# Causal masks of 64 columns, and the stores of the context sums issued by GpSimd instead of SyncE

## The chip, the cores and the metric

The kernel runs on one core of a Trainium2 chip. The core has a matrix engine (TensorE, PE in the rows; its weight loads are PEld), a vector engine (VectorE, DVE), an activation engine (ScalarE, ACT), GpSimd (POOL) and SyncE (SP), which here only issues DMAs. The engines run their own instruction streams and wait for each other by semaphores. TensorE writes to PSUM; the working memory is SBUF. The metric is the device time of one execution in microseconds.

## The reference

The input x is 4 sequences of 1024 tokens of 128 floats. Four blocks follow each other, each as x = x + layernorm(block(layernorm(x))). What matters here is the first, causal attention with 16 heads of 8 columns:

```python
logits = jnp.einsum('bhqd,bhkd->bhqk', q, k) * scale
causal_mask = jnp.triu(jnp.ones((T, T), dtype=bool), k=1)
neg = -jnp.finfo(logits.dtype).max
logits = jnp.where(causal_mask, neg, logits)
attn = _softmax(logits, axis=-1)
out = jnp.einsum('bhqk,bhkd->bhqd', attn, v)
```

The second block is a mixture of 16 experts (two of them per token) with a shared one, the third an attention with 16 heads of 8 columns and no mask, over all 1024 tokens, the fourth a chain of three low-rank corrected linear pairs with GELU.

## The kernel before

**The two attentions.** Both are written by the same functions for an object `at` (`at1` causal, `at2` not). The 64 heads (4 sequences of 16) go in 32 pairs; the two heads of a pair lie in the two halves of the partitions, rows 0 to 63 and 64 to 127, and their matmuls use the two halves of the array's rows. Q and K are split into bf16 parts (`scr`, in device memory) and loaded for each pair by SyncE into one of four buffers `Qop`, `Kop`.

A pair needs two passes over its logits. The first (`maxima`, L1102, tile `wide`) makes logits with the queries on the partitions; VectorE reduces them to a negated maximum per query (L901, `negm`). GpSimd splits these maxima into three bf16 parts (`split_maxima`, L542 to L548), TensorE turns them (L1112), ScalarE copies them out (`mst`, L665), and SyncE loads them as three more rows into `Qop` (`load_maxima`, L413). The second pass (`scores`, L1134, tile `bank`) makes the logits with the keys on the partitions, the maximum already subtracted; ScalarE takes the exponential (L677, `Pr`), and TensorE weighs the values with it (`weigh`, L1156, `Vop`), in four column groups (two parities of query tiles, two heads) that gather in one PSUM bank `pv`, 9 of 32 rows each: 8 sums and the denominator.

**Order on TensorE.** It is written out for all pairs. For every key tile `kt` of a pair `p`, two stretches follow each other: scores of one head beside maxima of the other head of pair `p + 2` (`side_by_side`), then half of the weighing of tile `kt - 1`. In the causal attention each stretch holds one score block and one maxima block on the diagonal.

**The mask.** `masked` (L1083) adds -3e38 to the 128 columns of a diagonal block by two more matmuls into the same place in PSUM: a stationary identity (`identb`, or `identx` with its halves swapped) of 64 rows and 128 columns, and the mask as the moving operand, half of it at a time. The half of the keys that lies in the head's own rows is taken with `identb`, the other with `identx`; one covers 128 columns, the other 64, as the triangle reaches. `identx` and the swapped masks are made at the start by VectorE (L798, L800) from a second load of the constants with their halves swapped (`swapped`, L623).

**From the sums to the projection.** When a pair is weighed, ScalarE copies `pv` to `cst` (`take_sums`, L685), which happens in the next pair behind its first key tile. SyncE then stores the four groups of 9 rows to `ctxT` in device memory (L443, four DMAs), standing in its queue behind the twelve loads for the pair four later (`load_pair`, L402, L404) and ahead of the loads of the next maxima (L413). GpSimd, which runs a hardware loop over groups of four pairs, copies the values for the pair four later (`stage`, L534; it waits for the copy of the sums), and once in four pairs loads the denominators of the group before (`sums_in`, L560, 32 KB), which VectorE inverts (L907) and GpSimd stores (`reciprocals_out`, L564). Behind the last group VectorE inverts the last denominators, and only then begins with the projection of the first half (`project_norm`, L930), which also needs its sums and reciprocals loaded (`project_load`, L432, L433). At the end SyncE issues these loads before the stores of the last pair.

The rest (layer norms, experts, the last block) is not touched by the diff.

Of the kernel before, what the change touches and what calls it, by code (L numbers as in the profile page):

```python
# [64 lines left out]
def stack_kernel(nc, A, out):  # L65
    ctx = ExitStack()
    with ctx:
# [18 lines left out]
        swapped = sb("swapped", [P, 3 * P])  # L86
        identx = sb("identx", [P, P], bf16)
        masks = sb("masks", [P, 2, 2, P], bf16)
# [146 lines left out]
        class Attention:  # L235
            def __init__(s, name, causal, scr, ctxT, rden):
# [48 lines left out]
                s.ctx_stored = [signal(f"{name}_ctx_stored{u}", 4 * 16, 16) for u in range(2)]  # L285
# [78 lines left out]
        def _(sp):  # L364
# [71 lines left out]
            def attention_dma(sp, at, parts_stored, pj):  # L436
                def store(it, u):
                    p = it * RING + u
                    sp.wait_ge(at.ctx_evac.handle, at.ctx_evac.at(p, 1))
                    for k in range(4):  # L440
                        par, a = k // 2, k % 2
                        dst = at.ctxT[bass.ds(p * 2 + a, 1)].rearrange("h d (j q i) -> (h d) q j i", q=2, i=P)[:, par]
                        sp.dma_start(dst, cst[u % 2][32 * k:32 * k + DH + 1, :].rearrange("r (j i) -> r j i", i=P))\  # L443
                            .then_inc(at.ctx_stored[u % 2].handle, 16)

                sp.wait_ge(parts_stored.handle, parts_stored.at(ROUNDS, 0))
                load_maxima(sp, at, 0, 0, 0)
                for it in range(PAIRS // RING - 1):
                    for u in range(RING):
                        load_maxima(sp, at, it * RING + u + 1, (u + 1) % RING, (u + 1) % 2)  # L450
                        load_pair(sp, at, it + 1, u)
                        store(it, u)
                for u in range(RING):
# [6 lines left out]
                    store(PAIRS // RING - 1, u)  # L460
# [36 lines left out]
        def _(pool):  # L497
# [30 lines left out]
            def stage_values(pool, at, evac):  # L528

                pool.wait_ge(evac.handle, evac.at(ROUNDS, 0))  # L530
                def stage(it, u):
                    p = it * RING + u
# [33 lines left out]
                def group(it, first=False, last=False):  # L566
                    for u in range(RING):
                        p = it * RING + u
                        if not (last and u == RING - 1):
                            split_maxima(p + 1, (u + 1) % 2)  # L570
                        if u == 2 and not first:
                            reciprocals_out(it - 1)
                        if not last:
                            stage(it + 1, u)
                        if u == 0 and not first:
                            sums_in(it - 1)

                for u in range(RING):
                    stage(0, u)
                split_maxima(0, 0)  # L580
                group(0, first=True)
                with pool.Fori(1, PAIRS // RING - 1) as it:
                    group(it)
                group(PAIRS // RING - 1, last=True)
# [35 lines left out]
        def _(act):  # L620
            act.dma_start(consts[:], A["consts"]).then_inc(early_in.handle, 16)
            for half in range(2):
                act.dma_start(swapped[HP * half:HP * (half + 1), :], A["consts"][HP * (1 - half):HP * (2 - half), 0:3 * P])\  # L623
                    .then_inc(early_in.handle, 16)
# [167 lines left out]
        def _(dve):  # L792
            dve.memset(mean_mat[:], 1.0 / D)
            dve.memset(eps_col[:], EPS)
            dve.wait_ge(early_in.handle, 13 * 16)
            dve.tensor_copy(ident[:], consts[:, CI:CI + P])
            dve.tensor_copy(identb[:], consts[:, CI:CI + P])
            dve.tensor_copy(identx[:], swapped[:, CI:CI + P])  # L798
            for s, src in enumerate((consts, swapped)):
                dve.tensor_copy(masks[:, :, s, :], src[:, CM:CM + 2 * P].rearrange("p (m i) -> p m i", m=2))  # L800
# [246 lines left out]
        def _(pe):  # L1047
# [4 lines left out]
            pe.wait_ge(early_in.handle, 13 * 16)  # L1052
# [23 lines left out]
            def attention(at, beside={}):  # L1076
                def masked(out, kind, a):

                    rows = slice(HP * a, HP * (a + 1))
                    for s, eye in enumerate((identb, identx)):  # L1080
                        half = a ^ s
                        c = slice(HP * half, P) if kind == M_QK else slice(0, HP * (half + 1))
                        last = pe.matmul(out[:, c], eye[rows, :], masks[rows, kind, s, c], start=False, stop=s == 1)  # L1083
# [325 lines left out]
```

## Time and profile before

| | us |
|---|---|
| median of 3 timed runs (1819.58 to 1829.63) | 1822.01 |
| profiled execution, its own time | 1817.88 |
| profiled execution, span | 1816.3 |
| TensorE busy (weight loads) | 1497.2 (623.5) |
| VectorE busy | 1337.1 |
| ScalarE busy | 1164.8 |
| GpSimd busy | 170.0 |

A share of busy time is an average over stages with different limits, so the stages are read apart: the causal attention lies between some 116 and 574 us, the experts and their norms up to about 960, the second attention from some 1013 to 1611, the last block behind it. The chain of waits follows the work that ended last back to what released it; what it does not name costs nothing at that place. A matmul's row gives its start and a modelled duration that includes its way through the array, so the price of matmuls in a row is read from start to start, not from the durations.

### The profile page before, as it was taken

What the parts mean: (1) busy time and instruction counts of PE and PEld (TensorE: products, weight loads), DVE (VectorE), ACT (ScalarE), POOL (GpSimd) and SP (SyncE); (2) the same over time, 40 slices, a digit from 0 to 9 for tenths busy, and PEclk for the clock granted to TensorE, in tenths of its full rate; (3) what the DMA queues carried; (4) which work ended last, traced back from release to release, by engine and by line L of the source; (5) the groups of instructions that cost most, each with busy time, mean ns of one, the idle gap of its engine ahead of it and who ended that gap; (6) DMA issues with size and microseconds to landing.
All of it is one profiled execution on the core that took longest, in us unless ns stands there. A gap on an engine that the chain in (4) does not pass through costs nothing.

```text
span 1816.3 us, 37987 instructions
## 1 busy us (share of the span) xinstructions
PE 1497.2 (82%) x14368; PEld 623.5 (34%) x14376; DVE 1337.1 (74%) x1884; ACT 1164.8 (64%) x2355; POOL 170.0 (9%) x416
## 2 busy tenths in 40 slices
PE   3489999999996599549964799999999999956655
PEld 2245555555543344334431122222222222223423
DVE  3758888888870544664458899999999999626766
ACT  4338877877774322522231599999999999944343
POOL 4300100100010000210002000000000000000000
PEclk9669999999996699868986799999999999987878
DMA  4321111111112100040004011111110101030000
GB/s 97 137 73 39 39 37 36 39 38 37 37 25 53 47 1 1 10 70 25 0 0 68 12 25 31 26 30 29 27 31 25 33 24 33 8 86 12 24 0 23
DMA packets 104495, 62.99 MB, mean 35 GB/s; under 512 B 69600, under 2 KB 85168, under 8 KB 104336
## 3 DMA queue, kind: packets, MB, share of 16 engines
q1 hardware_dynamic: 100976, 57.46, 13.5%
q0 software_dynamic: 1616, 1.89, 0.4%
q8 instruction: 108, 1.77, 0.4%
q10 hardware_dynamic: 1744, 1.45, 0.4%
q14 instruction: 51, 0.42, 0.1%
HBM read 40.03 MB, written 19.92 MB: 33 GB/s over the span
## 4 chain that ended last, share of the span: by engine, by line
PE 52%; ACT 24%; DVE 13%; issue 7%; DMA 1%; ACTq 0%; SPq 0%; DVEq 0%; POOL 0%; POOLq 0%
ACT Pr L677 20%; PE bank L1156 15%; PE bank L1134 10%; PE bank L1285 4%; PE wide L1271 3%; PE bank L1271 3%; PE wide L1102 3%; DVE negm L901 3%; DVE st L818 2%; ACT cst L685 2%; DVE qk L884 2%; PE wide L1049 2%; PE bank L1083 1%; PE wide L1083 1%; DVE yl L836 1%
## 5 line engine op out<-in xcount | busy, mean ns | idle before, releaser
L901 DVE TENSOR_REDUCE negm<-wide 128x1 f32<-128x1024 f32 (+3 forms) x896 | 945.3, 1105 | 116.5 <-PE wide L1083 91.7
L677 ACT ACTIVATE Pr<-bank 128x512 f32<-128x512 f32 (+3 forms) x1792 | 893.9, 553 | 121.5 <-PE bank L1083 57.3
L1156 PE MATMUL bank<-Pr,Vop 128*32 128x256 f32 (+1 forms) x6912 | 549.6, 378 | 27.3 <-ACT cst L685 26.6
L1102 PE MATMUL wide<-Kop,Qop 48*128 48x512 bf16 (+3 forms) x1792 | 528.5, 373 | 47.3 <-DVE negm L901 39.9
L1134 PE MATMUL bank<-Qop,Kop 51*128 51x512 bf16 (+3 forms) x1984 | 542.7, 344 | 12.4 <-issue 6.7
L1134 PEld LDWEIGHTS bank<-Qop,Kop 51*128 51x128 bf16 x1984 | 139.4, 94 | 337.3 <-ACT Pr L677 261.5
L1156 PEld LDWEIGHTS bank<-Pr,Vop 128*32 128x32 f32 x6912 | 142.6, 108 | 273.9 <-ACT Pr L677 124.6
L1102 PEld LDWEIGHTS wide<-Kop,Qop 48*128 48x128 bf16 x1792 | 118.7, 94 | 91.3 <-DVE negm L901 66.4
L1049 PE MATMUL wide<-ident,xn 128*128 128x128 f32 x128 | 30.5, 424 | 106.5 <-DVE xn L836 106.5
L1083 PE MATMUL wide<-masks,identb 64*128 64x128 bf16 (+1 forms) x512 | 102.7, 210 | 0.0
L1083 PE MATMUL bank<-masks,identb 64*128 64x128 bf16 (+1 forms) x512 | 102.6, 207 | 0.0
L1083 PE MATMUL bank<-masks,identx 64*128 64x64 bf16 (+1 forms) x512 | 100.6, 202 | 0.0
L1083 PE MATMUL wide<-masks,identx 64*128 64x64 bf16 (+1 forms) x512 | 100.5, 205 | 0.0
L534 POOL COPY Vop<-Vs 128x128 f32 (+1 forms) x64 | 18.2, 290 | 823.5 <-ACT cst L685 823.5
L642 ACT ACTIVATE sd<-var,eps_col 128x16 f32<-128x16 f32 x16 | 4.9, 308 | 137.6 <-DVE var L828 137.6
L907 DVE RECIPROCAL rec<-den 128x64 f32<-128x64 f32 x16 | 8.7, 544 | 93.1 <-DMA den<-ctxT 93.1
L748 ACT ACTIVATE Pr<-wide 128x512 f32<-128x512 f32 (+1 forms) x36 | 21.5, 596 | 85.0 <-PE wide L1273 63.0
L748 ACT ACTIVATE Pr<-bank 128x512 f32<-128x512 f32 (+1 forms) x36 | 21.5, 596 | 82.1 <-PE wide L1273 64.2
L593 POOL TENSOR_TENSOR x<-x,yl 128x512 f32<-128x512 f32 x16 | 26.2, 1638 | 480.3 <-ACT yl L646 479.5
L1285 PE MATMUL bank<-Pr,wd 128*128 128x512 f32 x128 | 66.2, 599 | 2.5 <-DVE Pr L1008 2.5
L1073 PE MATMUL wide<-WT,Pr 128*128 128x128 f32 x128 | 23.3, 366 | 50.7 <-DVE Pr L930 50.7
L1006 DVE TENSOR_TENSOR Pr<-Pr,wide 128x512 f32<-128x512 f32 x32 | 22.0, 687 | 57.2 <-ACT Pr L748 57.2
(212 smaller groups left out, 1592.0 us busy)
## 6 DMA issues: line engine op xcount, KB each, us to landing
ctxT<-cst SPq DMA_DIRECT2D x256, 18.0 KB
scr_0q<-parts SPq DMA_DIRECT2D x4, 768.0 KB, 3.9
scr_0k<-parts SPq DMA_DIRECT2D x4, 768.0 KB, 5.3
Qop<-scr_0q SPq DMA_DIRECT2D x64, 48.0 KB
Kop<-scr_0k SPq DMA_DIRECT2D x64, 48.0 KB
scr_1q<-parts SPq DMA_DIRECT2D x64, 48.0 KB, 2.2
scr_1k<-parts SPq DMA_DIRECT2D x64, 48.0 KB, 2.3
Qop<-scr_1q SPq DMA_DIRECT2D x64, 48.0 KB
```

The costliest lines, as they stand in the source:

```text
L677: act.activation(by_head(Pr[kt % 4])[:, a, c:c + n], at.bank[e][:, 0:n], ACT.Exp)\
L685: act.activation(cst[p % 2][:], pv, ACT.Copy).then_inc(at.ctx_evac.handle, 1)
L748: act.activation(sil[n % 2][0:rows, :], bank[3 * (n % 2)][0:rows, :], ACT.Silu).then_inc(e_sil.handle, 1)
L818: dve.bn_stats(st[:, j, :], src(j)).then_inc(nm.chain.handle, 1)
L901: dve.tensor_reduce(negm[u % 2][:, heads[0]:heads[-1] + 1, qt], src, AX.X, ALU.max, negate=True)\
L1049: return pe.transpose(dst, src, ident[:])
L1083: last = pe.matmul(out[:, c], eye[rows, :], masks[rows, kind, s, c], start=False, stop=s == 1)
L1102: last = pe.matmul(w[:, 0:m], Qop[u][rows, tok(qt)], Kop[u][rows, c:c + m], start=True, stop=not diag)
L1134: last = pe.matmul(at.bank[e][:, c:c + n[par]], Kop[u][rows, tok(kt)], q, start=True, stop=not diag)
L1156: last = pe.matmul(pv[32 * k:32 * k + 32, lo * P:hi * P], Vop[u][:, kt, a, :], by_head(Pr[kt % 4])[:, a, c:c + (hi - lo) * P], start=kt == ...
L1271: pe.matmul(bank[o + i], w[:, 2 * q - 2:2 * q, :].rearrange("d e i -> d (e i)"), xT[:, cols(u)], start=True, stop=True)
L1285: pe.matmul(bank[6], wd[:, q - 1, :] if q else swd[:], h2[n % 2][0:rows, :], start=q == 0, stop=q == EP).then_inc(e_down.handle, 1)
```

## The change

*Masks.* `identb` and `identx` as stationary operands, and `masks` as the moving one, are replaced by `corner_eye` and `corner`. Every diagonal block is still masked by two matmuls, now of 64 columns each: the columns 0 to 63 and 64 to 127 of the block. The moving operand `corner` is one triangle of 64 by 64, in which one extra row is -3e38 throughout (the row that the triangle leaves empty); the stationary `corner_eye` sends each key (or query) of the half on the diagonal to its row of the triangle, and those of the half that is masked whole to the full row. The second load of the constants falls away, and so do the three copies made of it; VectorE now makes the two small tensors by 28 small operations ahead of the first layer norm.

*Stores.* The four DMAs per pair that store the sums are issued by GpSimd instead of SyncE, and GpSimd's loop over groups is written out pair by pair. Within a pair's turn GpSimd now splits the next maxima, then waits for the copy of the sums of the pair before, stores them, and then copies values.

```diff
-                    for s, eye in enumerate((identb, identx)):
-                        half = a ^ s
-                        c = slice(HP * half, P) if kind == M_QK else slice(0, HP * (half + 1))
-                        last = pe.matmul(out[:, c], eye[rows, :], masks[rows, kind, s, c], start=False, stop=s == 1)
+                    for g in range(2):
+                        last = pe.matmul(out[:, g * HP:(g + 1) * HP], corner_eye[rows, kind, g, :], corner[rows, kind, :],
+                                         start=False, stop=g == 1)
...
-            dve.wait_ge(early_in.handle, 13 * 16)
+            dve.wait_ge(early_in.handle, 11 * 16)
...
-            dve.tensor_copy(identx[:], swapped[:, CI:CI + P])
-            for s, src in enumerate((consts, swapped)):
-                dve.tensor_copy(masks[:, :, s, :], src[:, CM:CM + 2 * P].rearrange("p (m i) -> p m i", m=2))
+            for a in range(2):
+                r = slice(HP * a, HP * (a + 1))
+                eye = consts[r, CI + HP * a:CI + HP * (a + 1)]
+                for kind, whole, crossing in ((M_QK, HP - 1, 1), (M_KQ, 0, 0)):
+                    tri = consts[r, CM + P * kind + HP * a:CM + P * kind + HP * (a + 1)]
+                    one = eye[:, whole:whole + 1].to_broadcast([HP, HP])
+                    dve.scalar_tensor_tensor(corner[r, kind, :], one, NEG, tri, ALU.mult, ALU.add)
+                    for g in range(2):
+                        own = corner_eye[r, kind, g, g * HP:(g + 1) * HP]
+                        rest = slice(0, HP - 1) if whole else slice(1, HP)
+                        dve.tensor_copy(own[:, rest], eye[:, rest])
+                        dve.memset(own[:, whole:whole + 1], 0.0)
+                        other = corner_eye[r, kind, g, (1 - g) * HP:(2 - g) * HP]
+                        if g == crossing:
+                            dve.tensor_copy(other, one)
+                        else:
+                            dve.memset(other, 0.0)
...
-            for half in range(2):
-                act.dma_start(swapped[HP * half:HP * (half + 1), :], A["consts"][HP * (1 - half):HP * (2 - half), 0:3 * P])\
-                    .then_inc(early_in.handle, 16)
...
-                        store(it, u)
...
-                    store(PAIRS // RING - 1, u)
...
+                def store(p):
+
+                    pool.wait_ge(at.ctx_evac.handle, at.ctx_evac.at(p, 1))
+                    for k in range(4):
+                        par, a = k // 2, k % 2
+                        dst = at.ctxT[p * 2 + a].rearrange("d (j q i) -> d q j i", q=2, i=P)[:, par]
+                        pool.dma_start(dst, cst[p % 2][32 * k:32 * k + DH + 1, :].rearrange("r (j i) -> r j i", i=P))\
+                            .then_inc(at.ctx_stored[p % 2].handle, 16)
...
+                for p in range(PAIRS):
+                    it, u = divmod(p, RING)
+                    if p + 1 < PAIRS:
+                        split_maxima(p + 1, (p + 1) % 2)
+                    if p:
+                        store(p - 1)
+                        if p + RING - 1 < PAIRS:
+                            stage(p + RING - 1)
+                    if it and u == 1:
+                        sums_in(it - 1)
+                    if it and u == 3:
+                        reciprocals_out(it - 1)
+                store(PAIRS - 1)
```

TensorE, in the last key tile of a causal pair, before (`wide` is a maxima block, `bank` a score block, the sizes are rows by columns of the moving operand):

```order
L1102 MATMUL wide<-Kop,Qop 128x128
L1083 MATMUL wide<-masks,identb 128x128
L1083 MATMUL wide<-masks,identx 128x64
L1134 MATMUL bank<-Qop,Kop 128x128
L1083 MATMUL bank<-masks,identb 128x128
L1083 MATMUL bank<-masks,identx 128x64
L1102 MATMUL wide<-Kop,Qop 128x128
L1083 MATMUL wide<-masks,identb 128x64
L1083 MATMUL wide<-masks,identx 128x128
```

The same place now:

```order
L1106 MATMUL wide<-Kop,Qop 128x128
L1086 MATMUL wide<-corner,corner_eye 128x64 x2
L1138 MATMUL bank<-Qop,Kop 128x128
L1086 MATMUL bank<-corner,corner_eye 128x64 x2
L1106 MATMUL wide<-Kop,Qop 128x128
L1086 MATMUL wide<-corner,corner_eye 128x64 x2
```

Nothing has moved; each pair of 128 and 64 columns has become a pair of 64 and 64.

GpSimd, in the causal attention's loop, one turn with the store of the reciprocals, before (`mp` are the parts of the maxima, `Vop` the staged values):

```order
L542 TENSOR_TENSOR mp<-negm,nought 128x2x8 [waits at1_mT_ready]
L543 ISA
L544 TENSOR_TENSOR mrem<-negm,mp 128x16 [waits at1_m_split]
L545 TENSOR_TENSOR mp<-negm,mp 128x2x8
L547 REGISTER_ALU
L548 TENSOR_TENSOR mp<-mrem,mp 128x2x8 [waits at1_m_split]
L564 ISA [waits at1_den_rec]
L564 DMA rden<-rec 128x64
L533 REGISTER_ALU
L534 ISA [waits at1_ctx_evac]
L534 COPY Vop<-Vs 128x2x8x8
```

One turn now, with the load of the denominators (`ctxT<-cst` are the stores):

```order
L530 TENSOR_TENSOR mp<-negm,nought 128x2x8 [waits at1_mT_ready,at1_mx_done]
L532 TENSOR_TENSOR mrem<-negm,mp 128x16 [waits at1_m_split]
L533 TENSOR_TENSOR mp<-negm,mp 128x2x8
L536 TENSOR_TENSOR mp<-mrem,mp 128x2x8 [waits at1_m_split]
L560 DMA ctxT<-cst 36x1x128 [waits at1_ctx_evac]
L560 DMA ctxT<-cst 36x1x128 x3
L522 COPY Vop<-Vs 128x2x8x8 [waits at1_ctx_evac]
L548 DMA den<-ctxT 128x1x64 [waits at1_rec_stored,at1_ctx_stored1,at1_ctx_stored0]
```

The four stores stand between the splitting and the copy of the values, and wait for the copy of the sums first; the load of the denominators stands behind them.

## Rows read from the trace of the kernel before

**Rows 1.** Chain of waits over one period of the first attention, shares by line.
```profile
by line: PE bank L1156 40.8%; PE bank L1134 22.3%; ACT Pr L677 8.6%; PE wide L1102 8.0%; issue 6.4%; PE bank L1083 4.7%; ACT cst L685 4.6%; PE wide L1083 3.4%; PE bank L1112 1.2%
```

**Rows 2.** Stretches: length, then busy us (instructions) by engine, PEclk, DMA share, GB/s.
```profile
303.00:316.92 13.92, 13.25 (x210) 7.16 (x208) 11.59 (x13) 11.07 (x26) 1.75 (x6) 1.00 0.14 39
1106.76:1125.21 18.45, 18.02 (x195) 4.54 (x193) 18.29 (x17) 17.90 (x35) 1.75 (x6) 1.00 0.12 30
```

**Rows 3.** Chain in order of time, around 303 us: start, us, piece.
```profile
301.80 0.16 PE wide L1102
...
302.19 0.36 PE bank L1156 x8
...
303.00 1.10 ACT Pr L677 x3
...
305.69 0.64 PE bank L1156 x8
306.33 0.27 PE bank L1134
...
306.90 0.57 PE bank L1156 x8
```

**Rows 4.** Timeline of TensorE, 301.8 to 302 us: start, us, line, tiles.
```profile
301.80 0.22 PE L1083 MATMUL bank<-masks,identb 64*128 64x128 bf16 x1
301.85 0.19 PE L1083 MATMUL wide<-masks,identx 64*128 64x64 bf16 x1
301.86 0.19 PE L1083 MATMUL bank<-masks,identx 64*128 64x64 bf16 x1
301.88 0.22 PE L1134 MATMUL bank<-Qop,Kop 51*128 51x128 bf16 x1
...
301.97 0.21 PE L1083 MATMUL bank<-masks,identx 64*128 64x128 bf16 x1
```

**Rows 5.** Waits, 200 to 500 us: us in total, times, longest.
```profile
ACT Pr L677 <- PE bank L1083: 35.4, 108, 0.4
```

**Rows 6.** Timelines of GpSimd, SyncE and VectorE, 302 to 317 us.
```profile
306.66 0.62 POOL L560 DMA_DIRECT2D den<-ctxT  x1 [0.65 <-issue]
...
308.91 3.71 SPq L443 DMA_DIRECT2D ctxT<-cst  x4
...
316.50 0.54 DVE L907 RECIPROCAL rec<-den 128x64 f32<-128x64 f32 x1
```

**Rows 7.** Line 901, 1100 to 1500 us: count, duration ns min/median/max.
```profile
L901 DVE TENSOR_REDUCE negm<-wide x348: 1161/1215/1225, 1099.1 to 1499.6; 128x1 f32<-128x1024 f32 x174
```

**Rows 8.** Chain in order of time at the ends of both attentions.
```profile
577.06 6.49 DMA ctxT<-cst
...
584.11 2.15 DMA den<-ctxT
...
1613.65 5.10 DMA ctxT<-cst
```

**Rows 9.** Timelines of ScalarE at the ends of both attentions.
```profile
573.06 0.60 ACT L685 ACTIVATE cst<-bank 128x512 f32<-128x512 f32 x1 [0.51 <-PE bank L1156]
...
1610.42 0.60 ACT L685 ACTIVATE cst<-bank 128x512 f32<-128x512 f32 x1 [1.19 <-PE bank L1156]
```

**Rows 10.** Stretches at the end of the first attention (columns as rows 2).
```profile
580.00:582.00 2.00, 0.00 (x0) 0.00 (x0) 0.00 (x0) 0.00 (x0) 0.00 (x0) 0.50 0.98 232
582.00:584.00 2.00, 0.00 (x0) 0.00 (x0) 0.00 (x0) 0.00 (x0) 0.00 (x0) 0.50 0.06 14
```

**Rows 11.** Chain in order of time over the first 27 us.
```profile
8.66 10.12 DMA bqkv<-in_L_attn_b_qkv
...
19.18 0.14 DVE identx L798
19.31 0.41 DVE masks L800 x2
```

**Rows 12.** Timeline of ScalarE's queue at the start.
```profile
1.42 1.18 ACTq L623 DMA_DIRECT2D swapped<-in_consts  x2
```

More of the change, by code:

```diff
@@ L85, in stack_kernel @@
         consts = sb("consts", [P, 3 * P + EP * P + E + 2])
-        swapped = sb("swapped", [P, 3 * P])
-        identx = sb("identx", [P, P], bf16)
-        masks = sb("masks", [P, 2, 2, P], bf16)
+        corner = sb("corner", [P, 2, HP], bf16)
+        corner_eye = sb("corner_eye", [P, 2, 2, P], bf16)
         sel = sb("sel", [P, EP, P], bf16)
@@ L284, in __init__ @@
                 s.ctx_evac = signal(f"{name}_ctx_evac", 1, RING)
-                s.ctx_stored = [signal(f"{name}_ctx_stored{u}", 4 * 16, 16) for u in range(2)]
+                s.ctx_stored = [signal(f"{name}_ctx_stored{u}", 4 * 16) for u in range(2)]
                 s.den_in = signal(f"{name}_den_in", 16)
@@ L436, in attention_dma @@
             def attention_dma(sp, at, parts_stored, pj):
[L437 to L444, printed above, removed]
                 sp.wait_ge(parts_stored.handle, parts_stored.at(ROUNDS, 0))
@@ L530, in stage_values, with stage @@
                 pool.wait_ge(evac.handle, evac.at(ROUNDS, 0))
-                def stage(it, u):
-                    p = it * RING + u
+                def stage(p):
+                    u = p % RING
                     pool.wait_ge(at.ctx_evac.handle, at.ctx_evac.at(p, 1 - RING))
@@ L564, in reciprocals_out @@
                     pool.dma_start(spread(at.rden[heads(it)]), rec[:]).then_inc(at.rec_stored.handle, 16)
[L566 to L579, printed above, removed]
-                split_maxima(0, 0)
[L581 to L584, printed above, removed]
+                def store(p):
[5 more added lines that the diff above has]
+                            .then_inc(at.ctx_stored[p % 2].handle, 16)
+                for p in range(RING):
+                    stage(p)
+                split_maxima(0, 0)
+                for p in range(PAIRS):
[11 more added lines that the diff above has]
+                store(PAIRS - 1)
                 sums_in(PAIRS // RING - 1)
@@ L1049, in turn @@
                 return pe.transpose(dst, src, ident[:])
-            pe.wait_ge(early_in.handle, 13 * 16)
+            pe.wait_ge(early_in.handle, 11 * 16)
             pe.wait_ge(const_made.handle, 1)
```

## The prediction

> **What bounds the kernel now.** I read the chain of waits first, then the stretches by engine, then the timelines of the places that the diff touches. The first attention (causal, the only one with masks) repeats every 13.92 us: the chain comes back to the same piece at 303.00 and 316.92, and its 32 pairs make about 446 of the 1816.3 us. In that period the chain is TensorE's for about four fifths: L1156, L1134 and L1102, and both L1083 entries, the masks, 4.7% + 3.4% [rows 1]. TensorE is busy 13.25 of 13.92 us at the full granted clock (1.00, so 2.4 GHz), VectorE 11.59, ScalarE 11.07 [rows 2]. Only from 303.00 to 305.69 does the chain run through ScalarE (the first exponentials of a pair, then the copy of the sums); from there to the next 303.00 it is TensorE without a gap [rows 3]. The second attention has no mask. There VectorE is busy 18.29 of 18.45 us per pair [rows 2] and sets the pace, so a gain on TensorE or on a queue is worth nothing inside it. Last, the two ends of the attentions and the first 20 us, where the chain goes through DMAs.
>
> **1. The masks.** A pair has 16 phases, the stretches between two blocks of L1156. Each holds one masked score block and one masked maxima block, of different heads, in different halves of the array's rows. Such a mask was 128 + 64 columns in two matmuls, and becomes 64 + 64 in two; count of matmuls and of weight loads is unchanged. Price of 64 columns: in one half of the rows the starts 301.80 and 301.97 enclose a 128, a 64, a 128 and a 64 column matmul, 384 columns in 0.17 us, so 28 ns for 64; the one step behind a 64 column mask, 301.86 to 301.88, is as short. The other half runs beside it, 0.01 us apart [rows 4]. So two masks that shrink side by side give 27 ns, not 54. Whole phases say the same. That from 306.33 to 306.90 has 1088 columns in each half (by the code: 384 + 512 + 192 of scores, 512 + 384 + 192 of maxima) and takes 0.57 us; that from 301.80 to 302.19 has 640 and takes 0.39 [rows 3]: 448 columns for 0.18 us, 2.5 columns per ns, although the shorter one holds more weight loads. Columns set a phase, beside some 0.12 us that stays.
> So each phase loses 64 columns, 27 ns. Two of the 16 lie in ScalarE's 2.69 us, where TensorE waits anyway; 14 x 27 ns = 0.375 us a pair, x 32 = 12.0 us. From below the gain is bounded by 0 (price unchanged, rival B), from above by all 16 phases, 13.8 us. What comes late next: ScalarE waits 35.4 us in 300 for masked blocks [rows 5], and with 13.92 - 11.07 = 2.85 us idle a pair it can follow a period that is 0.4 shorter; VectorE has 2.33 us. For the maxima of the first two pairs, ahead of the loop, I take nothing.
>
> **2. The stores inside the attentions.** SyncE loses four issues a pair, 3.71 us in sum; the loads of the maxima queued behind them go out earlier [rows 6], but the period's chain names no DMA [rows 1], so nobody gains. GpSimd gets the four. Its nearest row is its own DMA of the denominators, 0.62 us [rows 6]; 4 x 0.62 = 2.5 us on top of 1.75 busy [rows 2] leaves two thirds of the period free. Queued behind the four stand: the copy of the values for the pair three later (no hurry); the splitting of the next maxima, which now stands ahead of the wait for the sums instead of behind it; and the issue for the denominators, which moves from 306.66 to some 309.2 and lands by 312, ahead of VectorE's reciprocal at 316.50 [rows 6]. Cost taken: 0. In the second attention, with 0.16 us of VectorE's slack, GpSimd's work must not slow VectorE: its 348 reductions over 400 us, beside which GpSimd works and issues now, last 1161 to 1225 ns [rows 7], so no row shows such a slowing. Taken: 0, with both ends in rival C.
>
> **3. The ends of the attentions.** VectorE takes the last reciprocal before it may start the projection, and that needs the last pair's stores. Before, SyncE issued them behind the projection's loads (by the code 2 MB in four DMAs), and the chain waits 6.49 us for the last (landing 583.55), then 2.15 for the denominators, to 586.26 [rows 8]. The sums lie in SBUF at 573.06 + 0.60 = 573.66 [rows 9]. From GpSimd: four issues to 576.1, and 2.15 to land (as the denominators do) make 578.3 if the stores get their turn among the loads. If they stand behind them all, 582.3 to 582.5: the DMA share is 0.98 up to 582 and 0.06 after [rows 10]. The denominators come some 2.7 us behind, and the projection cannot start before its loads are in, about 582.2. The start moves from about 586.7 to between 582.2 and 585.7, a gain of 1.0 to 4.5. I take 3.5, nearer the free end, as 72 KB share the engines with loads that already move. The second end: sums at 1610.42 + 0.60, last store landed at 1613.65 + 5.10 = 1618.75 [rows 8, 9]; by the same sum 1615.7 to 1617.6, gain 1.1 to 3.1, taken 2.0.
> A page speaks against that. The Trainium skill, "DMA: Bandwidth & Descriptors", section "Rules for kernel authors", says that spreading DMAs over several issuing engines brings no bandwidth, since all run on the same 16 engines, and saves only issue time. By it the stores would land with the loads, and the sum would be 3.4 us smaller; no row of before has two loaded queues at an attention's end to decide it.
>
> **4. The start.** Two loads of swapped constants go, 1.18 us of issue on ScalarE's queue [rows 12], and the last load of that queue gates everything: 10.12 us of chain [rows 11]. VectorE loses three copies, 0.14 + 0.41 us on the chain [rows 11], and gets 28 small operations (4 multiply-adds, 12 copies, 12 memsets). The nearest row, a copy of 128x128, took 0.14 on the chain; the pieces are a quarter of it in elements, so between 0.06 (an estimate, half of the row) and 0.14 each, 1.7 to 3.9 us. I take 0.09, 2.5 us. So 2.5 - 0.55 - 1.2 = +0.8; the ends are 1.7 - 0.55 - 1.2 = 0 and 3.9 - 0.55 - 0 = +3.4.
>
> **Sum.** -12.0 + 0 + 0.8 - 3.5 - 2.0 = -16.7 us. The profiled execution took 1817.88 us (span 1816.3): 1801.2. The three timed runs have their median 4.1 us above it (1822.0) and their lowest 1.7 above; I add 1.8 and predict 1803.
>
> **Rivals.**
> A. *ScalarE takes over within a pair.* Its waits for masked blocks are 35.4 us in 108 pieces, 0.33 each [rows 5], so its slack in a phase is small. If in half of the phases an exponential, not TensorE, is what the next L1156 block then waits for, half of the 12.0 goes: 1809. Against it: the chain shows no ScalarE piece between 305.69 and the next 303.00.
> B. *The number of masks sets the price, not their width*: weight loads or issue. Four 64 column matmuls in a row per half, each with its own weights, have no row in before. Then term 1 is 0, and 0.8 - 5.5 leaves 1815. Against it: the 64 column step of 0.02 us already contains the next weight load [rows 4]. The Trainium skill speaks for it: "TensorE: Matmul & The Clock Gate", section "Packing small matmuls — row/col tiling", says that weight loads overlap running matmuls only in another row group; by this the load for the second mask of the same half would stand open. The trace does not agree: 0.17 us for 384 columns with four loads in one half [rows 4] leaves 0.01 us for all of them.
> C. *Slower: GpSimd's issues hold VectorE up.* Place: the second attention, where VectorE's slack is 0.16 us a pair. If VectorE stood still for the four issues, 2.5 - 0.16 = 2.3 us x 32 = 75 us would come on top: about 1878. It outweighs all gains from 0.16 + 16.7 / 32 = 0.7 us a pair, 0.17 us for each store. In the first attention 2.33 us of slack hide nearly all. Against it: the narrow spread of the reductions [rows 7].
> D. *The ends move by the issue time alone* (stores land behind the loads, as the page above would have it): -1.0 and -1.1 instead of -5.5: 1806.4.
>
> **Chances.** Forecast (masks by width, ends move) 0.68; A 0.11; B 0.10; D 0.07; C 0.04. About 0.5%, 9 us, is what a measurement of this kernel can tell from no change; against 1822 faster means below 1813. Forecast: 0.66 of 0.68 below it; A 0.08 of 0.11; D 0.05 of 0.07; B 0.01, with 0.07 the same and 0.02 slower; C slower. Together faster 0.80, same 0.14, slower 0.06. The forecast's own range is 1797 to 1811 (masks 9 to 13.8, start 0 to 3.4, ends 2.1 to 7.6, runs 0 to 4 above the profile). The range given runs from 1795 to 1816: it takes in A, D and B and leaves C and the outer edges, under 0.2.
>
> **What would show it.** Step 1: the period of the first attention 13.5 to 13.6 us, all masks 64x64, their chain share down by a third, the period of 18.45 unchanged. If the period stays at 13.9 with starts more than 0.04 us apart, B is right; if ScalarE's pieces appear between the phases, A. Step 2: GpSimd's issues near 0.62 us, the reductions still at 1215 ns. Step 3: the last store landing by 5 us after the copy of the sums, not 10. Step 4: the first BATCH_NORM within 2 us of 20.7. The prediction is wrong if the time is above 1813, and its mechanism is wrong if it is below that with a period of 13.9.

## The result

The changed kernel takes 1813.93 us (median of 8 executions, 1812.02 to 1824.42), the kernel before 1826.28 (8 executions, 1819.58 to 1832.92). The ratio is 0.9943, 95% interval 0.9919 to 0.9967: faster by 0.57%, some 10 us (the two medians lie 12.35 us apart). The forecast was 1803, 19 us below the median then known; the time lies inside the range given, but it is above 1813, the line at which the prediction calls itself wrong, and a third to nearly half of the gain did not come. The profiled execution of the changed kernel took 1814.73 us (span 1812.9), only 3.15 less than the profiled one of before. That the profiled executions and the medians disagree is itself one of the findings.

One pair of the first attention and one of the second, after the change, as stretches (length, then busy us and instructions of PE, PEld, DVE, ACT, POOL, then PEclk, DMA share, GB/s):

```profile
303.47:317.07 13.60, 12.88 (x212) 7.04 (x208) 11.61 (x14) 11.07 (x27) 3.83 (x10) 1.00 0.15 41
1100.00:1118.45 18.45, 18.02 (x197) 4.54 (x193) 18.29 (x18) 17.90 (x35) 3.83 (x10) 1.00 0.12 29
```

Beside [rows 2]: the first period is 13.60 instead of 13.92 us, TensorE's busy time in it 12.88 instead of 13.25, GpSimd's 3.83 instead of 1.75. The second attention hasn't moved. The groups of the page that the change made (line, engine, tiles, count, busy us, mean ns, then the idle time ahead of them):

```profile
L560 POOL DMA_DIRECT2D ctxT<-cst x256 | 139.7, 558 | 167.2 <-ACT cst L676 165.7
L1086 PE MATMUL bank<-corner,corner_eye 64*128 64x64 bf16 x1024 | 110.5, 193 | 0.0
```

A store costs GpSimd 0.558 us; every mask is 64x64. Now three places where the forecast and the trace part. First the start, on VectorE's timeline and GpSimd's (start, us, line, tiles):

```profile
17.67 1.23 DVE L787 COPY ident<-consts 128x128 f32<-128x128 f32 x1 [16.66 <-DMA bqkv<-in_L_attn_b_qkv]
18.89 0.20 DVE L795 SCALAR_TENSOR_TENSOR corner<-consts 64x64 bf16<-64x64 f32 x1
21.03 0.69 DVE L806 CAST sel<-consts 128x1024 bf16<-128x1024 f32 x1
22.09 3.19 DVE L823 BATCH_NORM_STATS2 st<-x 128x6 f32 x16
```
```profile
16.93 1.83 POOL L506 MEMSET wgtp<- 128x2048 bf16 x1
18.68 0.14 POOL L507 MEMSET nought<- 128x16 f32 x1
```

The last constants come at 17.67 instead of 18.81, as forecast, but the first copy then lasts 1.23 us (0.29 before): it is through only when GpSimd's long memset is, at 18.8. The 28 small operations run from 18.89 to 21.03.

Second, the end of the first attention (all engines, start and us):

```profile
572.06 0.60 ACT L676 ACTIVATE cst<-bank 128x512 f32<-128x512 f32 x1 [0.51 <-PE bank L1160]
572.79 0.60 SPq L432 DMA_DIRECT2D Pr<-rden  x1
572.94 2.17 POOL L560 DMA_DIRECT2D ctxT<-cst  x4 [14.73 <-ACT cst L676]
582.24 0.60 POOL L548 DMA_DIRECT2D den<-ctxT  x1 [7.13 <-issue]
584.91 1.22 DVE L935 TENSOR_TENSOR Pr<-Pr 128x512 f32<-128x512 f32 x2
```

The stores are issued by 575.1, yet GpSimd sits 7.13 us until they have landed and it can ask for the denominators, at 582.24: each store lands 7.2 us after its issue. From the copy of the sums to the projection's first product it is 12.85 us (13.69 before). At the second end the copy starts at 1607.69, the denominators are asked for at 1616.80, the product starts at 1619.49: 11.80 us, 11.58 before. Stretches of the first end (columns as above):

```profile
578.00:580.00 2.00, 0.00 (x0) 0.00 (x0) 0.00 (x0) 0.00 (x0) 0.00 (x0) 0.50 1.06 260
580.00:582.00 2.00, 0.00 (x0) 0.00 (x0) 0.00 (x0) 0.00 (x0) 0.00 (x0) 0.50 0.37 101
```

The DMA engines are full to some point after 580, then the loads are in; the last store, issued at 574.55, lands at about 581.7, no sooner.

Third, the last two pairs of the first attention, which I had priced like the others. Stretches from one copy of the sums to the next, before, then after:

```profile
541.72:561.07 19.35, 18.26 (x154) 6.89 (x152) 0.00 (x0) 11.56 (x28) 0.00 (x0) 0.65 0.03 6
561.07:573.06 11.99, 11.20 (x141) 4.89 (x139) 0.00 (x0) 9.04 (x23) 0.00 (x0) 1.00 0.04 8
```
```profile
534.78:554.59 19.81, 18.93 (x151) 6.69 (x150) 0.00 (x0) 11.45 (x28) 2.17 (x4) 0.54 0.03 5
554.59:572.06 17.47, 17.41 (x142) 6.21 (x140) 0.00 (x0) 9.28 (x23) 2.71 (x5) 0.55 0.03 7
```

There are no maxima left to make (VectorE 0.00), TensorE has some 150 matmuls instead of 212, and the granted clock, 1.00 until then, is down to 0.54 and 0.55 on the mean (0.50 is 1.2 GHz, 1.00 is 2.4). Before, the profiled execution had it back for the whole last pair (1.00); after, it did not. The two pairs took 31.34 and 37.28 us: 5.94 of the gain gone at a place that the change hardly touches.

### The profile page after: what moved, and what is told of

The parts are those of the page before. It is cut to its first block and busy times, and to the rows that moved or that the text cites. A ratio compares the mean times of both kernels' runs of the same rounds, so it can differ in the third digit from the quotient of the medians.

```text
span 1812.9 us, 37664 instructions
## 1 busy us (share of the span) xinstructions
PE 1494.0 (82%) x14368; PEld 620.4 (34%) x14376; DVE 1335.2 (74%) x1909; ACT 1164.5 (64%) x2355; POOL 309.9 (17%) x672
## 5 line engine op out<-in xcount | busy, mean ns | idle before, releaser
L560 POOL DMA_DIRECT2D ctxT<-cst x256 | 139.7, 558 | 167.2 <-ACT cst L676 165.7
L530 POOL TENSOR_TENSOR mp<-negm,nought 128x16 bf16<-128x16 f32 x64 | 13.8, 215 | 723.1 <-DVE negm L906 723.1
L1086 PE MATMUL bank<-corner,corner_eye 64*128 64x64 bf16 x1024 | 110.5, 193 | 0.0
L1086 PE MATMUL wide<-corner,corner_eye 64*128 64x64 bf16 x1024 | 110.0, 193 | 0.0
L1086 PEld LDWEIGHTS bank<-corner,corner_eye 64*128 64x128 bf16 x1024 | 92.7, 98 | 16.7 <-issue 3.8
L1086 PEld LDWEIGHTS wide<-corner,corner_eye 64*128 64x128 bf16 x1024 | 91.1, 98 | 13.8 <-issue 3.6
```

The source lines that it names most:

```text
L560: pool.dma_start(dst, cst[p % 2][32 * k:32 * k + DH + 1, :].rearrange("r (j i) -> r j i", i=P))\
L1086: last = pe.matmul(out[:, g * HP:(g + 1) * HP], corner_eye[rows, kind, g, :], corner[rows, kind, :], start=False, stop=g == 1)
```

## The experiments

Theory 1, from this reading: the masks pay by their width, 0.32 us a pair; the stores on GpSimd pay nothing, since they land with the loads; the start costs 1.4 us; and the executions differ by how long the granted clock stays low in the last two pairs. In the medians below "before" is the kernel before, run beside them on the same chip (for masks_only, stores_only, corner_late and filler 23 executions, 1824.75, mean granted clock 0.889 to 0.897). The other runs were taken later and on another chip, with their own executions of before (medians 1827.40 and 1825.58).

**The masks alone** (masks_only): the masks and their set-up, the stores left on SyncE.

> The masks of 64 columns and their set-up alone; the stores of the sums stay on SyncE's queue. Theory 1 (the width of the masks pays, the stores on GpSimd pay next to nothing): the pair of the first attention takes 13.60 us as in the changed kernel, the first copy of the sums comes 2.4 us later than in the kernel before, the stretch from the last copy of the sums to the projection is 13.7 us as before, and the time is that of the changed kernel plus 0 to 1.5 us, a ratio of 0.993 to 0.996. Theory 2 (the shorter pair comes from SyncE's freed queue, not from the masks): the pair takes 13.9 us and the ratio is 1.000 or above. Theory 3 (the low clock over the last two pairs of the first attention lasts longer because the masks shrank): these two pairs take 37 us, as in the changed kernel; if it was chance, anything from 31 to 37.

1815.79 us (6 executions), ratio 0.9946 [0.9929, 0.9963]. Pair 13.61; last copy of the sums to projection 13.05 us; last two pairs 20.05 and 18.11. Theory 2 falls: the masks are nearly the whole gain. Theory 3 isn't settled by it: 38.16 us for the two pairs fits either reading.

**The stores alone** (stores_only): GpSimd's stores with the masks of before.

> The stores of the sums on GpSimd's queue alone; masks of 128 + 64 columns as before. Theory 1: the pair takes 13.93 us and 18.45 us in the two attentions, nothing changes at the start, the first end is 0.8 us shorter (12.9 from the last copy of the sums to the projection), the second is as before (11.6 to 11.8), ratio 0.999 to 1.001. The forecast on record (the stores get their turn among the loads): the ends are shorter by 3.5 and 2.0 us, ratio 0.997. Theory 2 (the freed SyncE queue shortens the pair): 13.6 us a pair, ratio 0.993.

1831.29 us (12 executions, 1812.02 to 1836.40), ratio 1.0025 [1.0002, 1.0049]. Pairs 13.93 and 18.45 us; ends 12.67 and 11.29 us, 1.0 and 0.3 shorter, not 3.5 and 2.0. The median is higher than expected, and the clock goes with it: the 12 executions have 1812.0 us at a mean granted clock of 0.903, 1821.6 at 0.897, 1830.7 at 0.890, 1836.4 at 0.887, and in the profiled one the last two pairs took 20.38 + 18.69 us. Runs with the clock held, further down, take it out.

**The clock of the last two pairs** (filler): matmuls of the maxima's shape, read by nobody, in the last two pairs of the changed kernel.

```
                         if ahead is not None:
                             maxima(*ahead, kt, a, half)
+                        elif at.causal:
+                            filler(u, kt, a, half)   # Qop x Kop into wide, no signal
```

> The changed kernel, with matmuls of the maxima's shape issued for nobody in the last two pairs of the first attention, where no maxima are left. Theory 1 (the granted clock falls there because TensorE has less to do beside the scores, and that eats most of what the masks won): the granted clock stays 1.00 in both pairs, they take 12 to 13.6 us each instead of 19.8 and 17.5, and the time falls by 10 to 13 us against the changed kernel, ratio to the kernel before about 0.988. Rival 1 (the clock falls whatever TensorE does, after so many us of full work): 0.50 there as before and the pairs become longer, 20 us or more, ratio 0.996 to 1.000. Rival 2 (ScalarE or the waits set these pairs, and the low clock is a consequence that costs nothing): they take 17 to 20 us at a clock of 1.00, ratio unchanged.

1804.98 us (5 executions, 1801.82 to 1805.00), ratio 0.9884 [0.9865, 0.9903], 9 us below the changed kernel where 10 to 13 were expected. The two pairs:

```profile
532.55:546.04 13.49, 12.62 (x179) 5.83 (x176) 0.00 (x0) 11.07 (x28) 2.18 (x4) 1.00 0.04 8
546.04:557.76 11.72, 10.93 (x160) 4.85 (x157) 0.00 (x0) 9.03 (x23) 2.72 (x5) 1.00 0.05 11
```

25.21 us instead of 37.28, clock 1.00 throughout, though TensorE does more. Theory 1 holds and both rivals fall. In all six traces with these idle matmuls the clock stays at 1.00 over the two pairs. Without them it need not fall: of eight traces, seven have it low in at least one of the pairs, and one (one_mask_128, below) has it at 1.00 in both:

```profile
530.80:544.25 13.45, 12.42 (x137) 4.83 (x135) 0.00 (x0) 11.06 (x28) 2.18 (x4) 1.00 0.04 8
544.25:555.94 11.69, 10.87 (x127) 4.16 (x125) 0.00 (x0) 9.03 (x23) 2.72 (x5) 1.00 0.05 11
```

So without the matmuls of the maxima the clock can fall, with others in their place it did not, and what decides it from one execution to the next stays open. In the later runs with idle matmuls the executions spread over 6 to 11 us, where the kernel before beside them spreads over 20 to 22 (with more executions); that much of the spread comes from these pairs is likely, not shown.

**The set-up moved behind the first rounds** (corner_late): the 28 operations taken from the start and put ahead of VectorE's first maxima.

> The changed kernel with the 28 small VectorE operations moved from the start to behind the second round of the first projections, where VectorE has no work until the first maxima. Theory 1 (they cost 2.1 us of VectorE's time at the start, ahead of all): the first BATCH_NORM comes 2.1 us earlier, at about 20.0 us, the first copy of the sums 2 us earlier or more (137.5 to 138.2), and the time falls by 2 us against the changed kernel, ratio to the kernel before 0.992 to 0.994 if the changed kernel has 0.994. Rival (the copy of the identity beside GpSimd's memset, 1.23 us instead of 0.29, is what made the start late, and the next thing VectorE does will meet it as well): the copy is still 1.2 us; then the first BATCH_NORM is at 20.0 with it, and would be at 19.0 without it. If the start was hidden somewhere later, the first copy of the sums stays at 140.2.

1823.11 us (12 executions), ratio 0.9982 [0.9959, 1.0006]: against the expectation slower than the changed kernel (0.9943 [0.9919, 0.9967]; the intervals just touch). The first BATCH_NORM did come at 19.98 us. But VectorE was not free where I put them, and GpSimd was busy there. The stretch of the 28 operations:

```profile
80.19:87.04 6.85, 0.00 (x0) 0.00 (x0) 6.83 (x28) 0.00 (x0) 6.23 (x8) 0.50 0.30 102
```

6.85 us in place of 2.14, with GpSimd busy for 6.23 of them; the first reduction came at 88.37 instead of 83.15 (four other traces with the changed kernel's start have it at 80.72 to 81.29), the first copy of the sums at 144.70. The same operations cost three times as much beside GpSimd's work: the multiply-adds up to 2.07 us where they took 0.20 to 0.23 at the start, while the memsets among them stay at 0.06 to 0.09. The Trainium skill, "SBUF — State Buffer", section "Who interferes with whom", says that VectorE and GpSimd share one pair of ports, which VectorE's copies can use, and part of which its operations with two inputs in SBUF need, and which one engine holds for a whole instruction. This trace agrees, here and in the 1.23 us copy at the start.

**Before, with the clock held** (before_filler): the same idle matmuls in the kernel before.

> The kernel before, with the same idle matmuls in the last two pairs of the first attention as the run called filler has on the changed kernel; the two differ by the change alone, with the granted clock held at 1.00 in both. Theory 1 (what the change is worth beside the clock is 10.3 us from the masks, +2.4 at the start, 0.8 at the first end, nothing at the second, so some 9 us): 1812 to 1815 us, 8 to 10 us above filler's 1805.0, and little spread between executions. Forecast on record (16.7 us): 1820 or above. Rival (the clock in the last two pairs has no part in the gain that went missing): as the kernel before, 1818 to 1832, with its spread.

1814.23 us (7 executions, 1806.70 to 1817.30, so the little spread that was expected did not come), ratio to before 0.9925 [0.9889, 0.9961]; its two last pairs took 13.78 and 11.98 us. Against filler's 1804.98 the change is worth 9.25 us, as theory 1 said, but the two runs were taken on different chips, and their ratios to before make it 7.5 with several us of uncertainty. The traces are sharper. From the first copy of the sums to the last, before_filler, then filler:

```profile
138.76:568.39 429.63, 408.77 (x6335) 218.36 (x6331) 329.21 (x358) 341.27 (x802) 40.93 (x162) 1.00 0.14 35
137.96:557.76 419.80, 397.38 (x6335) 214.77 (x6331) 326.36 (x358) 341.32 (x803) 107.67 (x282) 1.00 0.14 36
```

At the same clock the change takes 9.83 us off the first attention.

**The loads held back** (loads_wait): in front of the projection's loads SyncE waits for the last four stores.

```
+                        for par in range(2):
+                            s = at.ctx_stored[par]
+                            sp.wait_ge(s.handle, s.at(PAIRS // 2, 0))
                         project_load(sp, pj, at, 0)
```

> The changed kernel, with the loads of the projection at the end of each attention held back until the last four stores of sums have landed. Theory 1 (the stores land late because they share the DMA engines with the loads issued ahead of them): the load of the denominators is issued 4.5 to 5.5 us after the last copy of the sums has ended, not 9.6 (first end) and 8.5 us (second), and the projection begins later all the same, 15 to 17 us after the copy, since now the loads are last. Rival (GpSimd's queue is slow by itself): the denominators are still issued 8 us or more after the copy.

1821.50 us (one execution). Timeline of the first end:

```profile
570.39 2.17 POOL L563 DMA_DIRECT2D ctxT<-cst  x4 [14.27 <-ACT cst L679]
574.00 0.61 SPq L431 DMA_DIRECT2D Pr<-ctxT  x1
574.40 0.61 POOL L551 DMA_DIRECT2D den<-ctxT  x1 [1.84 <-issue]
585.47 1.90 DVE L938 TENSOR_TENSOR Pr<-Pr 128x512 f32<-128x512 f32 x3 [5.46 <-DMA Pr<-rden]
```

The copy of the sums stands at 569.50 to 570.10. Without loads in flight the stores have landed 1.84 us after their issue has ended, not 7.13, and the denominators are asked for 4.3 us after the copy's end, not 9.6 (a little sooner than the 4.5 to 5.5 expected; at the second end it is 4.3 too). The projection begins at 585.47, 15.97 us after the copy's start, as its loads now come last. GpSimd's queue isn't slow; the stores wait their turn among the loads. The rule that the forecast weighed and set aside, that DMAs of several engines share the same 16 engines and gain only issue time (the Trainium skill, "DMA: Bandwidth & Descriptors", "Rules for kernel authors"), agrees with both runs.

**Width or number** (no_masks, one_mask_128): no masks at all; and one matmul of 128 columns in place of two of 64.

```
-                    for g in range(2):
-                        last = pe.matmul(out[:, g * HP:(g + 1) * HP], corner_eye[rows, kind, g, :], corner[rows, kind, :], ...)
+                    last = pe.matmul(out, corner_eye[rows, kind, 0, :], corner[rows].rearrange("p m i -> p (m i)"), ...)
```

> The changed kernel without the causal masks (both masks of every diagonal block are left out, so later keys count in the diagonal blocks). Theory 1 (columns set a phase; 64 columns fewer in each half gave 0.323 us a pair): 128 columns fewer in each half give 0.65 us or a little less, as more phases become ScalarE's: a period of 12.95 to 13.15 us. Rival (number of matmuls counts beside the width): the 64 matmuls of a pair that go give more than 0.65, a period below 12.9. Rival A of the forecast (ScalarE is next in most phases): above 13.3.

> The changed kernel with each mask as one matmul of 128 columns in place of two of 64 (the same columns, half as many matmuls and weight loads; the second half of the mask is wrong, so what is added isn't the mask). Theory 1 (width): 13.55 to 13.62 us a pair, as the changed kernel. Rival B (number): the gain of dropping 32 matmuls a pair shows, 13.3 us or below.

Both compute something else than the reference, and are read for their periods alone (one execution each, 1787.26 and 1797.98 us). One period of each as a stretch, no_masks and one_mask_128:

```profile
302.84:315.68 12.84, 11.97 (x145) 4.08 (x143) 11.04 (x13) 11.05 (x28) 3.30 (x9) 1.00 0.15 39
```
```profile
300.33:313.89 13.56, 12.82 (x179) 5.73 (x175) 11.62 (x14) 11.07 (x28) 3.84 (x10) 1.00 0.17 41
```

Half as many masks of the same columns: 13.56, 0.05 us less than 13.605 (0.323 below the 13.93 of before is the change's own gain). None: 12.84, 0.77 less, where width alone should have given 0.65; that is below 12.9, so here the rival, that the number counts beside the width, had it right. Width sets most of the price, and number adds about 0.05 for 32 matmuls. At the 27 ns for 64 columns that the prediction read, 0.323 us are 12 phases; 0.77 less 0.10 for the number of 64 matmuls, at 54 ns for 128 columns, are 12.4. So the loss is that of some twelve of the 16 phases, not 14 (an estimate: it takes each phase to feel the columns in full or not at all).

**The masks alone, clock held** (masks_filler): masks_only with the idle matmuls.

> Masks of 64 columns alone (stores on SyncE's queue), with the idle matmuls in the last two pairs of the first attention that hold the granted clock; it differs from the run called filler by the stores alone, and from the one called before_filler by the masks alone. Theory 1: 13.605 us a pair; the masks' part is 10.3 us less the 1.4 that VectorE loses at the start, and the stores' part 0.5 to 2: 1805.5 to 1807 us, against 1805.0 of filler and 1814.2 of before_filler. If the stores alone cost time, as the run called stores_only seemed to show (ratio 1.0025), it is faster than filler, below 1803.

1805.29 us (6 executions), ratio 0.9892 [0.9849, 0.9935]. From before_filler 1814.23 to 1805.29 the masks: 8.9 us. From there to filler's 1804.98 the stores: 0.3 us, not to be told from nothing. From the first copy of the sums to the last it takes 419.87 us, filler 419.80. So with the clock held the stores lose nothing, and what stores_only seemed to lose was the clock. Whether stores on GpSimd make the low clock more frequent stays open: 8 of those 12 executions had a mean clock of 0.890 or less and 2 of the 23 of before beside them, but 7 of the changed kernel's 8, with the same stores, had 0.893 to 0.895.

**The set-up in VectorE's idle stretch** (gap_corner): filler, with the 28 operations between norm and split of the first two rounds.

> The run called filler with the 28 small VectorE operations put between the norm and the splitting of each of the first two rounds, where VectorE stands idle for 8 us and GpSimd too. Theory 1 (they cost the start 2.1 us, and only the place made the run called corner_late dear): the first BATCH_NORM starts at 20.0 us instead of 22.1, the operations take 2 us in the idle stretch, the first reduction of the first attention is 2 us earlier than with filler, and the time falls by 1.5 to 2.5 us, to about 1803. Rival (what comes later absorbs it): the time of filler, 1805.

1800.58 us (6 executions), ratio 0.9866 [0.9824, 0.9907], 4.4 below filler, more than expected. Its stretch behind the first norm:

```profile
27.00:35.00 8.00, 8.00 (x34) 5.66 (x33) 2.13 (x29) 5.16 (x12) 0.00 (x0) 1.00 0.00 0
```

The operations take 2.1 us where VectorE waits anyway and GpSimd is idle (0.00). BATCH_NORM starts at 19.98; the first copy of the sums comes at 136.90 (137.96 with filler). The profiled executions differ by 1.7 us; the rest of the 4.4 I haven't found. The constants came at 16.72 here, and VectorE's first copy lasted 2.23 us, to 18.95: it began 0.95 us sooner than in the changed kernel and was through no sooner (18.90 there).

**The ends taken apart** (best): gap_corner, with the loads of the first half issued ahead of the last four pairs into buffers that are free there, and the last reciprocals behind the products of that half.

```
+                project_load(sp, pj, at, 0)          # ahead of the last group's loads
                 for u in range(RING):
...
-                reciprocals(PAIRS // RING - 1)       # ahead of the projection
+                return lambda: reciprocals(PAIRS // RING - 1)   # called behind its products
```

> The run called gap_corner, and at each attention's end the loads of the projection's first half are issued ahead of the last four pairs, into buffers that are free then, and the last reciprocals stand behind the products of that half instead of ahead of them. Theory 1 (the ends of the attentions are transfers that need not stand there: first the loads, then the denominators): the products begin within 2 us of the last copy of the sums instead of 13.0 and 11.8 behind it, each end is 9.5 to 11 us shorter, and the time about 1782 to 1785 us, a ratio of 0.976 to 0.978. Rival (the second half's loads and the denominators are then late for the second round, or the granted clock is lower for it): half of that, 1792.

1783.13 us (6 executions), ratio 0.9768 [0.9728, 0.9809]. Timeline of the first end:

```profile
562.94 0.60 ACT L674 ACTIVATE cst<-bank 128x512 f32<-128x512 f32 x1 [0.51 <-PE bank L1179]
563.00 2.50 DVE L918 TENSOR_TENSOR Pr<-parts 128x512 f32<-128x512 f32 x4 [25.74 <-issue]
563.83 2.18 POOL L558 DMA_DIRECT2D ctxT<-cst  x4 [8.98 <-ACT cst L674]
570.06 0.55 DVE L893 RECIPROCAL rec<-den 128x64 f32<-128x64 f32 x1 [4.57 <-DMA den<-ctxT]
```

The product starts 0.06 us after the copy's start, not 13 us; the reciprocal that used to gate it is seven us behind. It is not free there: VectorE waits 4.57 us for the denominators ahead of the norm, whose first BATCH_NORM comes 7.59 us after the copy, 15.60 with gap_corner (8.28 and 16.79 at the second end), so the gain to that point is some 8 us, not 13. A part is given back: the pair during which the loads run takes 17.80 us, the next 14.95, where 13.61 is the rule. On SyncE the loads of the next maxima (L413, from 511.63) stand behind four loads of 512 KB, the last of which lands 9.0 us after its issue, and TensorE waits 3.81 us ahead of the scores at 520.06; the granted clock, too, is below 1.00 there.

```profile
505.00:522.80 17.80, 13.45 (x207) 6.96 (x205) 11.02 (x13) 11.14 (x28) 3.30 (x9) 0.91 0.53 138
522.80:537.80 15.00, 14.98 (x209) 7.30 (x205) 11.44 (x16) 11.28 (x28) 3.60 (x9) 0.88 0.05 10
```

**The clock of the first pairs** (best_start): best, with idle matmuls between the maxima of the first two pairs too.

> The run called best, with idle matmuls also between the maxima of the first two pairs of the first attention, where TensorE waits for VectorE and the granted clock is 0.50 for 51 us. Theory 1 (as in the last two pairs, the clock stays up if TensorE is kept busy): the granted clock is 1.00 for most of that stretch, the first copy of the sums comes 4 to 9 us earlier, and the time falls by as much, to 1774 to 1780. Rival 1 (VectorE paces that stretch whatever the clock): less than 2 us. Rival 2 (the chip does not grant more there): 0.50 as before, and the idle matmuls cost some us.

1775.21 us (6 executions, 1770.65 to 1778.17), ratio 0.9718 [0.9675, 0.9760]: 2.8% faster than the kernel before. The same stretch without and with the idle matmuls:

```profile
87.00:138.00 51.00, 39.67 (x352) 21.06 (x352) 29.94 (x34) 16.57 (x38) 2.48 (x12) 0.61 0.35 93
```
```profile
87.00:138.00 51.00, 47.40 (x467) 23.82 (x466) 33.49 (x38) 20.68 (x48) 5.09 (x17) 0.87 0.37 97
```

The granted clock is 0.87 on the mean instead of 0.61, and the first copy of the sums comes at 132.54 instead of 137.51. That is 5.0 of the 7.9 us between the two medians; the rest isn't found, and the two profiled executions took 1777.28 (the quickest of best's six) and 1777.65 us.

## Why the prediction was right or wrong

**The masks, step 1.** The mechanism held: the price is the width, masks side by side count once, VectorE and ScalarE follow. The term was mis-sized: 14 phases, -0.375 us a pair, -12.0; measured -9.8 at the same clock. TensorE's busy time did shrink by 0.37 a pair, but its idle time grew from 0.67 to 0.72, so the period lost 0.323. So the phases that something else than TensorE ends were, it seems, not only the two I left out. And 32 pairs was two too many: the last two have no maxima and run at a clock of their own. 30 x 0.323 = 9.7.

**The stores inside the attentions, step 2.** Right. Issue 0.558 us where 0.62 was taken, second period unchanged, the reductions of 1100 to 1500 us at a median of 1220 ns (1215 in [rows 7]). GpSimd's issues do not hold VectorE up there.

**The ends, step 3.** The step that failed most: "if the stores get their turn among the loads". I took 3.5 and 2.0 because 72 KB looked small against 2 MB. Measured: 0.84 and -0.22, from one trace of each kernel; over all traces with unchanged ends the stretch is 13.05 to 14.50 and 11.24 to 11.73 us with the stores on SyncE (four), 12.67 to 13.48 and 11.09 to 11.81 on GpSimd (seven), so some 0.7 and nothing. The last store was to land within 5 us of the copy of the sums; it took 9. Rival D, to which I gave 0.07, describes it (1.0 and 1.1), and even its second number was too high. The rows of before could not show it, but the order of the work could: at the first end the issue of the fourth load begins at 572.79, and the first store from GpSimd is issued at 572.94. A store that comes behind the loads waits for most of their bytes.

**The start, step 4.** Three sub-terms: 28 operations 2.5 (measured 2.14), copies -0.55 (taken as it was), arrival -1.2 (worth 0.2, which is what is left of the 1.40). The arrival moved as forecast and bought next to nothing, as VectorE's copy then ran into GpSimd's long memset; before, it began at 18.81, when that memset was within 0.2 us of its end. BATCH_NORM came 1.40 us later, where I had +0.8. How much of that reaches the first attention the traces don't settle: with the changed kernel's start the first copy of the sums comes at 140.19 (its own trace), 137.96 (filler) and 137.67 (loads_wait), with that of before at 137.77 and 138.76 (before_filler). I had asked what bounds the start now, not what is late next once the constants come sooner.

**The sum.** The measured terms give -9.7 + 1.4 - 0.84 + 0.22 = -8.9 us, against -16.7; of the 7.8 us between them the ends make 4.9, the masks 2.3 and the start 0.6. With the clock held the whole change measured -9.25. That the two are so close is in part luck, as the terms of the start and of the second end lie within what one trace differs from the next.

**From the profile to the median.** I added 1.8 us to the profiled execution. But at 1817.88 it was quicker than all 23 executions of before beside the first four runs (the lowest 1820.54; of the 22 beside the later runs two were quicker), and its last pair had the clock back. The median of three, 1822.01, was low as well: with five more executions it is 1826.28. The profiled execution of the changed kernel was an ordinary one. That is for the most part why the profiles differ by 3.15 us and the timed runs by some 10: 3.15 + 5.94 from the last two pairs is 9.1. From 1826.28 the measured terms lead to 1817.4; that the changed kernel's median is 3.5 us below this no trace accounts for.

**The rivals.** A: no; ScalarE's waits for masked blocks went from 35.4 [rows 5] to 32.3 us in the same 300 us, and the loss to waiting is 0.05 us a pair, not half. B: no, though the number costs a little; that the weight loads of one half stay hidden, as read from [rows 4], stands. C: no. D: yes, at both ends.

## What to carry to other kernels

When a wait at the end of a stage goes, ask which bytes are already queued on the DMA engines ahead of the new transfer; here moving the issue to another engine didn't move it past them, while issuing the big loads earlier into a free buffer did. Compare two kernels over stretches at the same granted clock, and look at what TensorE does where the work beside it runs out: here one execution's profile sat 7 us from the median, about 6 of them probably for that. Before an operation is moved to where an engine "is idle", look at what the engines beside it do there.

## What the runs showed of the hardware

That more work makes TensorE faster: with no maxima beside the scores the granted clock of the last two pairs fell to 0.54 on the mean, and 24 idle matmuls a pair (by the code) brought them from 37.28 to 25.21 us, though one trace without them had 25.14. That four stores of 18 KB issued behind 2 MB of loads landed 7.2 us after their issue, and within 1.84 us of the last issue's end with the loads held back. And that 28 small VectorE operations take 2.1 us beside an idle GpSimd and 6.85 beside a busy one.
